# Attention over all pairs: one comparison per head, a copy on another engine, and scatters in two stages

## The chip, the core and the metric

The kernel runs on 1 core of one Trainium2 chip, as one program in which each engine (TensorE as PE, VectorE as DVE, ScalarE as ACT, GpSimd as POOL, SyncE as SP) runs its own list of instructions and meets the others at semaphores. The metric is the device time of one execution in microseconds (us); lower is better. Execution times are medians of several runs; one more execution is recorded by the hardware profiler, and the rows below come from that.

## What is computed

Four graph blocks, each behind a layer norm and a ReLU and added to the input, over 3125 nodes of 128 features and 103125 directed edges (a self loop per node among them). The change touches the second and the third block:

```python
def _gat_layer(h, src, dst, Ws, Wd, a_s, a_d, bias):
    xs = (h @ Ws).reshape(N, H, C)
    xd = (h @ Wd).reshape(N, H, C)
    e = sum(xs * a_s, axis=-1)[src] + sum(xd * a_d, axis=-1)[dst]
    e = jax.nn.leaky_relu(e, 0.2)
    ex = jnp.exp(e - segment_max(e, dst, N)[dst])
    alpha = ex / (segment_sum(ex, dst, N)[dst] + EPS)
    out = segment_sum(xs[src] * alpha[:, :, None], dst, N)
    return out.reshape(N, H * C) + bias            # three layers, H = 4 heads of C = 32

def gcn_conv(feat, src, dst, W, b):                # two of them, then two dense layers
    h = feat * norm_src[:, None]
    agg = segment_sum(h[src], dst, n) @ W          # or h @ W first where W is the narrower way
    return relu(agg * norm_dst[:, None] + b)

h = jnp.maximum(_layernorm(x), 0.0); x = x + _L0_gnn_ref(h, ...)   # attention over relations
h = jnp.maximum(_layernorm(x), 0.0); x = x + _L1_gnn_ref(h, ...)   # three _gat_layer
h = jnp.maximum(_layernorm(x), 0.0); x = x + _L2_gnn_ref(h, ...)   # two gcn_conv
h = jnp.maximum(_layernorm(x), 0.0); x = x + _L3_gnn_ref(h, ...)   # composed attention, edge types
```

## The kernel before

The 3125 nodes are 25 blocks (NB) of 128 rows, in an order sorted by degree (`c.perms[0]`). Ahead of the four graph blocks two sorts of the edges run; each ends in scatters that put one 8-byte payload per edge into a table in device memory (`c.ells`), 128 edges to an instruction, 806 instructions to a sort (`z.filled`). The first sort's scatters stand in the sort itself (L247). The second sort's table, `c.ells[1]`, is read only by the last graph block, so its scatters stand beside other work.

`graph_attention` (L1844) treats a layer as attention over all pairs. For each block of 128 target nodes and each of four heads, a row of 3125 logits is made, with `c.logs` holding the logarithm of the number of edges per pair. POOL gathers one block's rows of `c.logs` into `gat_logs` (L1941), two blocks ahead of need at most. DVE makes the logits in `peaks` (L2110): source part plus own part, the larger of the two branches of the leaky ReLU (`scalar_tensor_tensor`, L2114, in two halves of 1562 and 1563 columns), then the logs added and the row's peak found (L2118). ACT takes the exponential (L2034) in two pieces. PE turns the row in 25 squares (L1987), ACT copies them from PSUM (L2042, seven copies a head), and PE multiplies them with the features into a sum per head (L1993); ACT copies the sum (L2047) and PE turns it into the block's finished rows in PSUM bank 6 (L2002). DVE copies those into `res` (`take`, L2121 to L2123) behind the second head of the next block. Two logit buffers alternate by head, so DVE runs two heads ahead of PE at most (it waits for `turned`).

POOL carries the second sort's scatters in the same loop: a part of 10 or 11 per block behind the block's gather (L1947), from a stage that SP loads (L1927, L1928), over 75 parts (PARTS). POOL's gather of block i waits until the peaks of block i-2 are found. The first layer's first two blocks have no such wait, nor do the first two blocks of a later layer once the layer before has found its peaks, so there POOL runs its scatters one after the other.

`graph_convolution` (L2188) computes the two sums as dense products with `c.counts` (number of edges per pair): 25 loads of 128 rows of counts (SP, L2251) into a ring of four buffers, each multiplied in 14 records of the trace, over seven parts of up to 512 columns (PE, L2281). SP reloads a buffer when PE has released it. POOL scatters x by rows of 512 bytes into a table (`scatter_rows`, L725, 25 instructions), waits for the first convolution's result, and gathers it in the sorted order (L2268, 25 instructions). Between and behind the sums stand evictions by DVE (L2355), small products (L2294, L2300, L2307, L2312), ACT's activations and stores. Every block of code ends with all engines meeting; the next stage begins with SP's store L2705.

Of the kernel before, what the change touches and what calls it, by code (L numbers as in the profile page):

```python
# [5 lines left out]
P = 128  # L6
D = 128
# [21 lines left out]
class Shapes:  # L29
    def __init__(self, nodes, edges, tiles):  # L30
# [5 lines left out]
        self.filled = -(-edges // P)  # L36
        self.steps = tiles // S
# [1806 lines left out]
def graph_attention(nc, top, z, c, a, x, h, res, work):  # L1844
# [13 lines left out]
    PART = -(-z.filled // PARTS)  # L1858
    starts = [n * z.filled // PARTS for n in range(PARTS + 1)]
    REAL = z.nodes  # L1860
    HALF = REAL // 2
    assert EARLY < REAL
    with ExitStack() as ctx:
# [49 lines left out]
        with nc.Block() as block:  # L1913
# [116 lines left out]
            def _(act):  # L2030
# [17 lines left out]

                def heads(layer, i, first=False):
                    for t in range(HEADS):  # L2050
# [4 lines left out]
                        move(n)  # L2055

                for layer in range(LAYERS):
# [22 lines left out]
                    move_sum((layer + 1) * ITEMS - 1, HEADS - 1)  # L2080

            @block.vector
            def _(v):
# [26 lines left out]
                def peaks(i, n, t, k, unused):  # L2110
                    if not unused:
                        v.wait_ge(turned, n * QUADS + (-QUADS))
                    for part in (slice(0, HALF), slice(HALF, REAL)):
                        V.scalar_tensor_tensor(out=logit[t % 2][:, part], in0=source_row[:, t, part],  # L2114
                                               scalar=own[:, bass.ds(i, 1), t:t + 1].rearrange("p a b -> p (a b)"),
                                               in1=low_row[t][:, part], op0=ALU.add, op1=ALU.max)
# [3 lines left out]

                def take(i, n):  # L2121
                    v.wait_ge(out_ready, n + 1)
                    V.tensor_copy(res[:, bass.ds(i, 1), :].rearrange("p a d -> p (a d)"), ps[:, 6, 0:D]).then_inc(out_taken, 1)  # L2123

                def heads(layer, i, k, earlier, first=False):
                    v.wait_ge(logs_in[k], earlier * 16 + (layer * ((NB + 1 - k) // 2) * 16 + 16))
                    for t in range(HEADS):
                        n = i * HEADS + (layer * ITEMS + t)
                        peaks(i, n, t, k, unused=(first and not layer and t < 2))
                        if t == 1 and not first:  # L2130
                            take(i + (-1), i + (layer * NB - 1))

                for layer in range(LAYERS):
# [28 lines left out]
                    take(NB - 1, (layer + 1) * NB - 1)  # L2162
# [25 lines left out]
def graph_convolution(nc, top, z, c, a, x, h, res, work):  # L2188
# [9 lines left out]
    GROUPS = -(-NB // GROUP_OF)  # L2198
    with ExitStack() as ctx:
# [11 lines left out]
        sumT = sb("gcn_sumT", [P, WHOLE])  # L2211
        ps = ctx.enter_context(nc.psum_tensor("gcn_ps", [P, 8, 512], F32))
        weights_in = sem("l2_weights_in")
        norms_ready, roots_ready, norm_out, norm_in = (sem("l2_norms_ready"), sem("l2_roots_ready"), sem("l2_norm_out"),
# [24 lines left out]
        with nc.Block() as block:  # L2239

            @block.sync
            def _(sp):
                for to, of in loads:
# [20 lines left out]
            def _(pool):  # L2264
                scatter_rows(pool, z, c.perms[0], c.table, x, x_out)
# [599 lines left out]
```

## Time and profile before

| | |
|---|---|
| median of 3 runs | 12654.59 us (12653.55 to 12656.44) |
| profiled execution | 12717.77 us |
| its span, first to last instruction | 12715.9 us |
| attention block, of that span | about 7812 to 10397 us |
| its three loops over blocks | 7885 to 8650, 8743 to 9512, 9604 to 10376 us |
| convolution block | about 10419 to 10795 us |
| busy over the whole span: PE, DVE, ACT, POOL | 54%, 58%, 43%, 48% |

In the rows below a line of a timeline has the start in us, the duration in us (of a run of like instructions together), the engine, the line of the kernel, the operation, what is written and read, the count, and in brackets the idle time ahead with what ended it. The names behind "DMA" in such brackets are inferred and at times another semaphore's. A POOL instruction's time is the issue of the transfer, not its landing.

### The profile page before, as it was taken

To read this page: it belongs to the slowest core of one execution; us is meant where nothing else is said; L and a number is where in the kernel's file an instruction comes from. 1 tells how busy PE (TensorE), PEld (TensorE's weight loads), DVE (VectorE), ACT (ScalarE), POOL (GpSimd) and SP (SyncE) were. 2 spreads that over 40 slices of the span, in tenths; PEclk is the share of its full clock that TensorE was granted. 3 is DMA by queue.
4 is the path that set the end of the run, shared out by engine and by line. 5 is a ranking of instruction groups with operands and counts; after the bars stand their busy time and mean duration, and the time that the engine had idled before them with its cause. 6 is when DMAs were issued, how large, how long until landed. Compare 5 with 4: busy or idle time off the path is not lost. (4 is left out here: it accounts for less than half of the span.)

```text
span 12715.9 us, 212700 instructions
## 1 busy us (share of the span) xinstructions
PE 6805.7 (54%) x62098; PEld 5279.0 (42%) x62099; DVE 7383.8 (58%) x20819; ACT 5454.3 (43%) x11558; POOL 6118.4 (48%) x5470
## 2 busy tenths in 40 slices
PE   3222238545444455444444445876777868456655
PEld 2111126434333344333333333554555544355554
DVE  8222288554555545555455556987888961455555
ACT  2000020344444445444444444986886850233332
POOL 1555510215554555545555553874675740555554
PEclk7555555566666666666666667998998989677777
DMA  1000001351111111111111111211111136211211
GB/s 28 20 20 17 14 19 65 111 183 36 36 35 34 36 35 35 36 34 35 35 35 35 35 35 36 58 53 43 52 52 42 52 100 223 37 37 36 36 37 36
DMA packets 409900, 615.72 MB, mean 48 GB/s; under 512 B 266423, under 2 KB 323345, under 8 KB 386089
## 3 DMA queue, kind: packets, MB, share of 16 engines
q0 software_dynamic: 183568, 368.87, 11.9%
q1 hardware_dynamic: 158736, 160.31, 4.0%
q10 hardware_dynamic: 67497, 85.32, 1.9%
q8 instruction: 50, 0.82, 0.0%
q14 instruction: 49, 0.40, 0.0%
HBM read 510.99 MB, written 104.71 MB: 48 GB/s over the span
## 5 line engine op out<-in xcount | busy, mean ns | idle before, releaser
L931 POOL DMA_INDIRECT l_land<-table,l_words x2624 | 2535.3, 966 | 2391.1 <-DVE message L1721 1022.6
L1546 PE MATMUL left_product_ps<-k_w,messageT 128*128 128x128 f32 x5136 | 1100.0, 380 | 2039.4 <-ACT messageT L1585 1754.8
L1546 PEld LDWEIGHTS left_product_ps<-k_w,messageT 128*128 128x128 f32 x5136 | 936.0, 273 | 2239.5 <-ACT messageT L1585 1917.1
L1947 POOL DMA_INDIRECT ell<-gat_stage_pay,gat_stage_at x806 | 1534.6, 1904 | 258.8 <-issue 245.4
L2505 PE MATMUL rel_ps<-relation_parts,hot 128*128 128x128 bf16 x11328 | 1025.2, 258 | 713.2 <-issue 700.6
L2505 PEld LDWEIGHTS rel_ps<-relation_parts,hot 128*128 128x128 bf16 x11328 | 893.3, 119 | 830.2 <-issue 816.4
L931 POOL DMA_INDIRECT l_land<-table_l,l_words x848 | 816.7, 963 | 761.9 <-DVE message L1721 499.4
L2042 ACT COPY gat_probT<-gat_ps 128x512 f32<-128x512 f32 (+1 forms) x2100 | 1019.6, 552 | 243.6 <-PE gat_ps L1987 121.4
L247 POOL DMA_INDIRECT ell<-pay,position x806 | 775.8, 962 | 598.2 <-DVEq L591 338.9
L1601 ACT ACTIVATE weighed<-kept,l_prob 128x128 f32 x3120 | 988.2, 391 | 67.8 <-ACT l_prob L1076 49.0
L1721 DVE TENSOR_TENSOR message<-l_land,rel_ps 128x512 f32<-128x512 f32 x642 | 439.2, 684 | 876.3 <-PE rel_ps L1532 507.1
L1063 DVE CUSTOM_DVE_ANT_0 product<-right,left_now 128x128 f32<-128x128 f32 x3120 | 705.2, 287 | 204.3 <-issue 196.5
L1993 PE MATMUL gat_ps<-gat_probT,h 128*32 128x128 f32 x15000 | 751.3, 288 | 103.2 <-issue 80.7
L1532 PE MATMUL rel_ps<-relation_parts,hotT 128*128 128x256 bf16 x3888 | 802.9, 366 | 5.5 <-issue 4.9
L1729 DVE TENSOR_REDUCE part<-weighed 128x128 f32<-128x1024 f32 x393 | 748.0, 1903 | 0.0
L1585 ACT COPY messageT<-left_turned_ps 128x512 f32<-128x512 f32 x642 | 375.6, 585 | 850.8 <-DMA pair_x_now<-in_x,perm 272.5
L1987 PE MATMUL gat_ps<-ident,gat_logit 128*128 128x128 f32 x3750 | 590.1, 290 | 242.6 <-ACT gat_logit L2034 223.9
L348 ACT CAST coarse<-count (+1 forms) x34 | 40.5, 1192 | 1579.9 <-DVE count L491 1556.5
L1987 PE MATMUL gat_ps<-ident,work 128*128 128x128 f32 x3750 | 594.8, 290 | 183.9 <-ACT work L2034 142.7
L284 PE MATMUL match_ps<-loT 128*128 128x128 f16 x1632 | 247.4, 307 | 779.3 <-DVE loT L529 522.8
L1076 ACT ACTIVATE l_prob<-l_shifted,l_fall 128x9 f32<-128x9 f32 x506 | 154.6, 306 | 1168.3 <-DVE l_fall L1070 1077.9
L2114 DVE SCALAR_TENSOR_TENSOR work<-gat_source_row,gat_own,gat_low_row 128x1562 f32<-128x1562 f32 (+1 forms) x300 | 540.3, 1843 | 108.0 <-PE gat_ps L1987 87.9
(365 smaller groups left out, 15437.3 us busy)
## 6 DMA issues: line engine op xcount, KB each, us to landing
gcn_edges<-counts SPq DMA_DIRECT2D x50, 1600.0 KB
rows<-low_dram SPq DMA_DIRECT2D x34, 1536.0 KB
l_land<-table,l_words POOLq DMA_INDIRECT x2624
counts<-pair_turned_sb ACTq DMA_DIRECT2D x12, 3200.0 KB
logs<-pair_logs ACTq DMA_DIRECT2D x12, 3200.0 KB, 18.2
l_land<-table_l,l_words POOLq DMA_INDIRECT x848
ell<-pay,position POOLq DMA_INDIRECT x806
ell<-gat_stage_pay,gat_stage_at POOLq DMA_INDIRECT x806
```

Source lines behind the costliest of these rows:

```text
L247: pool.indirect_dma_start(c.ells[0][:, :], bass.IndirectOffsetOnAxis(ap=position[:, 0, t:t + 1], axis=0), pay[:, t, :], None).then_inc(pla ...
L931: pool.indirect_dma_start(self.land[:, p, s, :], None, table[:, :], bass.IndirectOffsetOnAxis(ap=self.words[:, p, s, 0:1], axis=0)).then_i ...
L1063: return self.nc.vector.tensor_tensor_reduce(product, rows, own, op0=ALU.mult, op1=ALU.add, scale=-1.0, scalar=0.0, accum_out=self.fall[:, ...
L1532: mm = pe.matmul(rel_ps[:, pair, :].rearrange("p s d -> p (s d)"), hotT[:, k * (H // 2) + j, :], parts[:, t, :, :].rearrange("p s d -> p ( ...
L1546: mm = pe.matmul(right_ps[:, k * H + j, :], messageT[:, k, j, :], k_w[:, :], start=True, stop=True)
L1601: last = nc.scalar.activation(weighed[:, s, :], kept[:, bass.ds(n % 2, 1), s, :].rearrange("p a d -> p (a d)"), ACT.Copy, scale=soft.prob[ ...
L1729: V.tensor_reduce(part[:, :], weighed[:, :, :].rearrange("p s f -> p f s"), AX.X, ALU.add)
L1947: pool.indirect_dma_start(c.ells[1][:, :], bass.IndirectOffsetOnAxis(ap=stage_at[n % 2][:, t:t + 1], axis=0), stage_pay[n % 2][:, t, :], N ...
L1987: mm = pe.transpose(ps[:, q % 4, r * P:(r + 1) * P], logit[t % 2][:, j * P:(j + 1) * P], c.ident[:, :])
L1993: mm = pe.matmul(ps[C * r:C * (r + 1), 4 + t % 2, 0:P], xs[:, 4 * q + r, t * C:(t + 1) * C], probT[:, q % 4 * 4 + r, :], start=(q == 0), s ...
L2042: nc.scalar.copy(probT[:, q % 4 * 4:q % 4 * 4 + rows_of(q), :].rearrange("p r d -> p (r d)"), ps[:, q % 4, 0:rows_of(q) * P]).then_inc(mov ...
L2505: mm = pe.matmul(rel_ps[:, k * H + s, :], hot[:, k, g, s, :], parts[:, g, t, :], start=(g == 0 and t == 0), stop=(g == PARTS - 1 and t == 2))
```

## The change

- `z.dealt` is two thirds of the 806 scatters, 537. `graph_attention` deals out only these over its 75 parts (7 or 8 per block).
- `graph_convolution` places the other 269 (REST) on POOL: 134 (FORMER) between `scatter_rows` and the wait for the first convolution's result, 135 behind the gathers, and POOL waits for all of them to land. Two loads on SP, ahead of the weights, bring their positions and payloads.
- `peaks` does all 3125 columns in one `scalar_tensor_tensor`.
- `take` goes from DVE (behind the second head) to ACT (behind the first head's copies). The layer's last one stands behind `move_sum`, and DVE waits for it.

```diff
+        self.dealt = 2 * self.filled // 3
...
 graph_attention
-    PART = -(-z.filled // PARTS)
-    starts = [n * z.filled // PARTS for n in range(PARTS + 1)]
+    PART = -(-z.dealt // PARTS)
+    starts = [n * z.dealt // PARTS for n in range(PARTS + 1)]
...
 act
+                def take(i, n):
+                    act.wait_ge(out_ready, n + 1)
+                    nc.scalar.copy(res[:, bass.ds(i, 1), :].rearrange("p a d -> p (a d)"), ps[:, 6, 0:D]).then_inc(out_taken, 1)
...
                         move(n)
+                        if t == 0 and not first:
+                            take(i + (-1), i + (layer * NB - 1))
...
                     move_sum((layer + 1) * ITEMS - 1, HEADS - 1)
+                    take(NB - 1, (layer + 1) * NB - 1)
...
 vector, peaks
-                    for part in (slice(0, HALF), slice(HALF, REAL)):
-                        V.scalar_tensor_tensor(out=logit[t % 2][:, part], in0=source_row[:, t, part],
-                                               scalar=own[:, bass.ds(i, 1), t:t + 1].rearrange("p a b -> p (a b)"),
-                                               in1=low_row[t][:, part], op0=ALU.add, op1=ALU.max)
+                    V.scalar_tensor_tensor(out=logit[t % 2][:, 0:REAL], in0=source_row[:, t, 0:REAL],
+                                           scalar=own[:, bass.ds(i, 1), t:t + 1].rearrange("p a b -> p (a b)"),
+                                           in1=low_row[t][:, 0:REAL], op0=ALU.add, op1=ALU.max)
...
-                        if t == 1 and not first:
-                            take(i + (-1), i + (layer * NB - 1))
...
-                    take(NB - 1, (layer + 1) * NB - 1)
+                    v.wait_ge(out_taken, (layer + 1) * NB + 1)
...
 graph_convolution
+    REST = z.filled - z.dealt
+    FORMER = REST // 2
...
+                sp.dma_start(rest_at[:, :], c.position_dram[:, z.dealt:z.filled]).then_inc(rest_in, 16)
+                sp.dma_start(rest_pay[:, :, :], a["payloads"][1][:, z.dealt:z.filled, :]).then_inc(rest_in, 16)
                 for to, of in loads:
...
+                def place(first, end):
+                    for t in range(first, end):
+                        pool.indirect_dma_start(c.ells[1][:, :], bass.IndirectOffsetOnAxis(ap=rest_at[:, t:t + 1], axis=0),
+                                                rest_pay[:, t, :], None).then_inc(rest_out, 16)
+
                 scatter_rows(pool, z, c.perms[0], c.table, x, x_out)
+                pool.wait_ge(rest_in, 32)
+                place(0, FORMER)
                 pool.wait_ge(second_out, 16 * BANKS)
...
+                place(FORMER, REST)
+                pool.wait_ge(rest_out, 16 * REST)
```

## Rows read from the trace of the kernel before

**Rows 1.** Windows: busy us (count) by engine over one loop, granted clock

```profile
7885.00:8650.00 765.00, 602.19 (x7631) 432.75 (x7632) 700.81 (x425) 667.85 (x1191) 538.49 (x273) 0.95 0.18 51
```

**Rows 2.** Timeline of DVE in a quiet stretch of layer 1's loop

```profile
8205.08 3.60 DVE L2114 SCALAR_TENSOR_TENSOR work<-gat_source_row,gat_own,gat_low_row 128x1562 f32<-128x1562 f32 x2
...
8212.14 3.60 DVE L2114 SCALAR_TENSOR_TENSOR gat_logit<-gat_source_row,gat_own,x 128x1562 f32<-128x1562 f32 x2
...
8226.24 0.29 DVE L2123 COPY res<-gat_ps 128x128 f32 x1
```

**Rows 3.** Groups by line: count | busy us, mean ns | idle before

```profile
L2114 DVE SCALAR_TENSOR_TENSOR work<-gat_source_row,gat_own,gat_low_row 128x1562 f32<-128x1562 f32 (+1 forms) x300 | 540.3, 1843 | 108.0 <-PE gat_ps L1987 87.9 <-DMA other_deg<-degree_dram,perm 19.8
...
L2118 DVE CUSTOM_DVE_ANT_0 work<-work,gat_logs 128x3125 f32<-128x3125 f32 x150 | 512.5, 3417 | 17.1
...
L2114 DVE SCALAR_TENSOR_TENSOR gat_logit<-gat_source_row,gat_own,x 128x1562 f32<-128x1562 f32 (+1 forms) x150 | 270.2, 1843 | 48.4 <-DMA other_deg<-degree_dram,perm 31.2 <-PE gat_ps L1987 16.4 <-issue 0.3
...
L2047 ACT COPY gat_sumT<-gat_ps 128x128 f32<-128x128 f32 x300 | 74.1, 247 | 52.0 <-DMA pair_x_now<-in_x,perm 49.1 <-PE gat_ps L1993 2.8
```

**Rows 4.** Timeline of POOL inside the same loop

```profile
8202.76 3.23 POOL L1947 DMA_INDIRECT ell<-gat_stage_pay,gat_stage_at  x1 [0.31 <-issue]
```

**Rows 5.** Timeline of ACT behind a stall in that loop, two heads' starts

```profile
8569.26 1.58 ACT L2034 ACTIVATE gat_logit<-gat_logit,gat_peak 128x1536 f32<-128x1536 f32 x1 [0.32 <-issue]
...
8576.09 1.58 ACT L2034 ACTIVATE work<-work,gat_peak 128x1536 f32<-128x1536 f32 x1
```

**Rows 6.** Timeline of DVE at the ends of layers 1 and 3

```profile
8682.61 0.29 DVE L2123 COPY res<-gat_ps 128x128 f32<-128x128 f32 x1 [35.56 <-PE gat_ps L2002]
...
10383.94 0.29 DVE L2123 COPY res<-gat_ps 128x128 f32<-128x128 f32 x1 [8.54 <-PE gat_ps L2002]
```

**Rows 7.** Timeline of POOL ahead of the first loop

```profile
7829.65 0.97 POOL L1947 DMA_INDIRECT ell<-gat_stage_pay,gat_stage_at  x1 [0.30 <-issue]
...
7839.77 0.96 POOL L1947 DMA_INDIRECT ell<-gat_stage_pay,gat_stage_at  x1 [0.30 <-issue]
```

**Rows 8.** Windows in the first sort, late in a burst of POOL's scatters

```profile
346.00:356.00 10.00, 0.00 (x0) 0.00 (x0) 0.00 (x0) 0.00 (x0) 7.59 (x8) 0.50 0.02 1
```

**Rows 9.** Timeline of DVE behind that burst

```profile
360.43 0.26 DVE L540 TENSOR_TENSOR picked<-looked_ps,hi_hot 128x100 f32<-128x100 f32 x1 [31.51 <-remote]
```

**Rows 10.** Timeline of POOL in the convolutions: row scatters, then gathers

```profile
10453.37 0.96 POOL L725 DMA_INDIRECT table<-x,perm  x1 [0.30 <-issue]
...
10615.09 0.98 POOL L2268 DMA_INDIRECT work<-table_h,perm  x1 [160.76 <-DMA table_h<-res]
...
10645.09 0.94 POOL L2268 DMA_INDIRECT work<-table_h,perm  x1 [0.30 <-issue]
```

**Rows 11.** Timelines of PE, DVE and SP in and behind the convolutions

```profile
10430.08 29.07 PE L2281 MATMUL gcn_ps<-gcn_edges,work 128*128 128x512 f32 x70 [46.18 <-DMA gcn_edges<-counts]
10472.26 110.77 PE L2281 MATMUL gcn_ps<-gcn_edges,work 128*128 128x512 f32 x280 [13.11 <-DMA gcn_edges<-counts]
...
10622.66 137.52 PE L2281 MATMUL gcn_ps<-gcn_edges,work 128*128 128x512 f32 x350 [10.50 <-issue]
...
10583.15 1.29 DVE L2355 TENSOR_TENSOR gcn_sumT<-gcn_ps,gcn_norm_row 128x512 f32<-128x512 f32 x2 [158.69 <-PE gcn_ps L2281]
...
10760.22 3.88 DVE L2355 TENSOR_TENSOR gcn_sumT<-gcn_ps,gcn_norm_row 128x512 f32<-128x512 f32 x7 [147.57 <-PE gcn_ps L2281]
...
10794.39 0.38 SPq L2705 DMA_DIRECT2D table<-x  x1
```

**Rows 12.** Timelines of PE and ACT at the end of layer 1

```profile
8653.73 0.41 PE L1993 MATMUL gat_ps<-gat_probT,h 128*32 128x128 f32 x2
...
8659.51 0.64 PE L1993 MATMUL gat_ps<-gat_probT,h 128*32 128x128 f32 x3 [1.14 <-issue]
...
8665.94 0.58 ACT L2042 COPY gat_probT<-gat_ps 128x512 f32<-128x512 f32 x1 [8.66 <-DMA other_deg<-degree_dram,perm]
8679.99 0.27 ACT L2042 COPY gat_probT<-gat_ps 128x128 f32<-128x128 f32 x1 [13.47 <-DMA other_deg<-degree_dram,perm]
```

More of the change, by code:

```diff
@@ L1857, in graph_attention @@
     PARTS = LAYERS * NB
-    PART = -(-z.filled // PARTS)
-    starts = [n * z.filled // PARTS for n in range(PARTS + 1)]
+    PART = -(-z.dealt // PARTS)
+    starts = [n * z.dealt // PARTS for n in range(PARTS + 1)]
     REAL = z.nodes
-    HALF = REAL // 2
     assert EARLY < REAL
@@ L2119, in peaks @@
                                            scale=-1.0, scalar=3.0e38, accum_out=peak[:, t:t + 1]).then_inc(peak_ready, 1)
-                def take(i, n):
-                    v.wait_ge(out_ready, n + 1)
-                    V.tensor_copy(res[:, bass.ds(i, 1), :].rearrange("p a d -> p (a d)"), ps[:, 6, 0:D]).then_inc(out_taken, 1)
                 def heads(layer, i, k, earlier, first=False):
@@ L2211, in graph_convolution @@
         sumT = sb("gcn_sumT", [P, WHOLE])
+        rest_at, rest_pay = sb("gcn_rest_at", [P, REST], I32), sb("gcn_rest_pay", [P, REST, 2], I32)
         ps = ctx.enter_context(nc.psum_tensor("gcn_ps", [P, 8, 512], F32))
         weights_in = sem("l2_weights_in")
+        rest_in, rest_out = sem("l2_rest_in"), sem("l2_rest_out")
         norms_ready, roots_ready, norm_out, norm_in = (sem("l2_norms_ready"), sem("l2_roots_ready"), sem("l2_norm_out"),
```

## The prediction

> **What bounds the kernel now.** The page's chain of waits stops after a few instructions, so I passed over it. The change touches the three attention loops and the convolutions, so I read the windows of the loops first: in 765 us DVE is busy 701, ACT 668, PE 602, POOL 538 [rows 1]. Three engines share the work so closely that a cut on one soon meets the next. The DVE timeline of a quiet head shows the pace: two L2114 instructions fill 3.60 us, L2118 takes nearly all of the rest, and the next head starts 7.06 after the last; once a block L2123 (0.29, some 0.2 until the next starts) adds to it [rows 2, 3]. A block is 4 x 7.06 + 0.2 = 28.4 us with DVE busy from end to end, so **DVE sets the quiet block**. ACT's own floor is 6.83 per head, seen where it restarts behind a stall [rows 5].
>
> Quiet blocks are not everything. DVE also idles ahead of L2114, 108.0 and 48.4 us in its two largest groups, 156 us over three layers, in waits for PE [rows 3]. And at the end of layer 1 DVE waits 35.56 us for the last block where at the end of layer 3, with no POOL work queued, it waits 8.54 [rows 6]. In the first case POOL runs 22 scatters without pause. The scatters' own price is 0.96 plus 0.30 between two: 8 steps from 7829.65 to 7839.77, 1.265 us each [rows 7]. What their bursts do to others is the question of this change: late in the first sort's burst of 48 such scatters PE and DVE do nothing at all in 10 us [rows 8], and DVE's wait for PE that ends behind it is 31.51 long [rows 9].
>
> **The attention's part.** (i) DVE. The two L2114 of 1562 and 1563 columns (1843 ns each) become one of 3125. Its bounds are L2118's 3417 ns for 3125 columns and the pair's 3.60 [rows 2, 3]; it is one instruction of two inputs like L2118, so I take 3.47 and a head of 6.93. L2123 goes from DVE (0.20). A block saves 4 x 0.13 + 0.20 = 0.7 at most. ACT takes a copy of 128x128 from PSUM, for which L2047 is the row (247 ns) [rows 3]: 4 x 6.83 + 0.24 = 27.56 for ACT against 4 x 6.93 = 27.72 for DVE. The copy stands behind move(n) of the next block's first head; its wait (out_ready) was met ahead of that move's last piece, behind it on ACT is the second head's exponential, and PE's next write to bank 6 waits for it; DVE no longer does. With two engines within 0.2 us of each other some hand-over stays, so I take 0.6 of the 0.7: 72 blocks x 0.6 = 43, and 2 at the layers' ends: **45 us (0 to 53)**. Merging costs POOL something: inside a head each of its DMA instructions ends only where a DVE instruction has ended (3.23 us for what costs 0.96 alone) [rows 4]. DVE has 12 such ends per block now, for 10.75 scatters and a gather; after the change 8, for 7.16 and a gather. POOL falls behind by 0.16 per block, under 4 instructions per layer.
>
> The Trainium skill (SBUF — State Buffer, Who interferes with whom) has DVE and GpSimd share a port pair as an exclusive lock, held through an instruction, and a DVE instruction with two SBUF inputs contend with a GpSimd read. The trace agrees: the 3.23 us [rows 4].
>
> (ii) Bursts at the layers' ends. About 8 fewer scatters at each of two (10 us each) and 7 fewer ahead of layer 1's first heads (9): **29 us (0 to 29)**. (iii) The waits inside loops. A third of the scatters goes, so I take a third of 156: **52 us**, between all of it and a loss of 15 (POOL's new lag, four instructions at the end of each layer, 3 x 4 x 1.265). Sum **126 us** (bounds -15 and 238; I expect 45 to 200).
>
> **The convolutions' part.** 269 scatters: 134 on POOL behind the row scatters, whose last ends at 10454.33, then the wait for second_out and the 25 gathers (10615.09 to 10646.03), then 135, and the block ends when they have landed [rows 10]. Two more loads on SP ahead of the counts, 0.43 us each, cost 0.9.
> - *POOL's queue alone.* 10454.6 + 134 x 1.265 = 10624; the gathers start 9 us late, end at 10656, 135 x 1.265 = 171 make 10827, and 10 for DVE's locks and the landing 10837. The next stage's first store stands at 10794.39 [rows 11]: **+43 us**, with nothing else disturbed. POOL, which waited for the sums, becomes their end.
> - *With late signals.* The bursts' effect, looked at instruction by instruction, is less on PE than on those that wait for PE. In the end of layer 1 PE goes on in pieces: 2, 4, 2, 4, 1 and 3 matmuls from 8653.73 to 8660.15, 2.5 per us; ACT's copies of finished banks come 8.66 and 13.47 us late [rows 12]. The sums run 350 matmuls in 137.52 us, 2.55 per us [rows 11]: PE could about keep that. But after each sum the evictions are a chain of DVE, PE and ACT, 31.9 us from 10583.15 to the gathers, 34.2 from 10760.22 to the store [rows 10, 11]. I take their pace in a burst from the layers' ends: 8.54 us of work took 35.56, so 0.24 [rows 6]. The former burst ends at 10625; by then 42 x 0.24 = 10 of 32 are done, and the gathers come at 10647 (+31), ending at 10678. The latter burst ends at 10855 with its landing. PE's second sum ends at 10647 + 145 = 10792; of the last 34.2 us 59 x 0.24 = 14 fit beside the burst, 20 follow: 10871, **+76 us**. This I take. Bounds: 43, and 323 if PE stood through both bursts: 152 us from 10472, where the first sum resumes behind the norms, to 10624, and 171 [rows 11].
>
> **Rivals.**
> - *Main case, 0.38:* DVE and ACT come late, PE goes on. 12654.6 + 76 - 126 = **12605**.
> - *A, 0.22: the convolution's bursts disturb nobody.* 12654.6 + 43 - 126 = **12572**. For it: 25 row scatters at the same 1.265 ran beside 70 matmuls of the first sum, 29.07 us without a gap [rows 10, 11]. Against it: those carry 512 bytes per row, these 8, and the stretches that stall all have small payloads.
> - *B, 0.30: slower, since PE starves too.* A counts load waits until PE has released one of four buffers. A buffer is 14 matmuls, 5.5 us; three of them are 16.5, less at most 7 for the load (loads keep pace with PE, so 5.5 at most, and some 1.5 to land): 9.5 us of slack. ACT's 8.66 is inside it, so is most of what a short burst does; the first sort's burst has DVE waiting 31.51 us on PE [rows 9], and these bursts are three times longer. At 31.5 four buffers take 31.5 + 12.5 = 44 instead of 22, and PE keeps half its pace: 76 of the first sum's last 111 us [rows 11] are done when its burst ends, so it ends at 10660, 77 late; in the second burst PE does 85 of the 113 us that the gathers' time leaves; with what follows the whole is +164. At the pace of 0.24 it is +245. 12654.6 + 164 - 126 = 12693, or 12774: **about 12730**. It decides where SP's wait for PE comes over 9.5 us late.
> - *D, 0.10: POOL becomes the loops' bound.* Eight openings a block for 8.16 instructions: 8.16 x 3.47 = 28.3 us a block, as now, and the stalls stay. Only (ii) is left: 12654.6 + 76 - 29 = **12702**. Against it: a block of slack between a gather and its use.
>
> By the Trainium skill (SBUF — State Buffer, same section) DMA never contends with a compute engine, and PE and ACT never wait on anyone; by that rule it would be case A, 12572. ACT's 13.47 us in the burst speaks against it here [rows 12].
>
> **How the numbers follow.** The profiled run took 12717.77 us, 63 above the median of 12654.59; stalls in it are perhaps a little long, so the terms are differences from that run put to the median. 0.2% is 25 us, about what a measurement can tell from none. The main case is faster by 50 us; its gain can lie from 45 to 200, its cost from 43 to 102 (102 where nothing of the evictions fits beside a burst), so of its 0.38 I give 0.30 to faster, 0.06 to no difference, 0.02 to slower. A: 0.20, 0.02, 0. B: 0.01, 0.05, 0.24. D: 0, 0.03, 0.07. Sum 0.51, 0.16, 0.33. The main case alone would reach from 12545 to 12675. The range takes in A, most of B and D: 12545 to 12790.
>
> **What would show it.** (i) L2114 x300 at about 3.47 us, quiet heads at 6.93 to 6.97, a block at 27.7 to 27.9; L2123's copy on ACT at 0.25. Wrong if blocks stay at 28.3 with POOL's gathers late (D). (ii) Waits at the ends of layers 1 and 2 of about 25 us. (iii) Waits in the loops of about 110 us. Convolutions: the first sum ending near 10583 of today's count, gathers some 31 us later than now, the store 76 later, PE's second sum without long gaps. In A the evictions take their 32 and 34 us beside the bursts; in B PE waits on gcn_edges inside the sums, and SP's loads come long after the last matmul of a buffer. What would make it wrong above all is the size of what a long burst of 8-byte scatters does to signals: no row has 134 in one run.

## The result: slower by 1.1%, and where the time went

The changed kernel takes 12788.5 us (median of 6 runs, 12777.39 to 12800.51) against 12654.07 of the kernel before (median of 6, 12633.8 to 12664.15): ratio 1.011, interval 1.0097 to 1.0123. That is 134 us slower where 50 faster was forecast, and close to the upper end of the range.

Its profiled execution took 12775.65 us. Two stages changed, and they changed against each other. Measured from the first load of a stage on SP to the first load or store of the next:

| stage | before (first profile) | before (second profile) | after |
|---|---|---|---|
| attention | 2607.0 | 2510.4 | 2397.1 |
| convolutions | 375.2 | 374.5 | 681.1 |

The two ends of the convolutions in the changed kernel, SP's timeline, to be read against the store in [rows 11]:

```profile
10170.59 0.33 SPq L2247 DMA_DIRECT2D gcn_rest_at<-position_dram  x1
...
10851.65 0.38 SPq L2720 DMA_DIRECT2D table<-x  x1
```

The attention gained 113 us by one profile and 210 by the other, the convolutions lost 306. Of the two profiles of the kernel before, the first was 97 us longer in just the attention (the second one stands among the experiments). By the execution times, which leave 134 of the 306, the attention gained about 172.

**The attention, near the forecast.** The groups by line of the changed kernel (count, then busy us and mean ns, then the idle time ahead), to be read against [rows 3], with the convolutions' matmuls and scatters in the same list:

```profile
L2120 DVE SCALAR_TENSOR_TENSOR work<-gat_source_row,gat_own,gat_low_row 128x3125 f32<-128x3125 f32 x150 | 521.3, 3476 | 1.4
...
L2296 PE MATMUL gcn_ps<-gcn_edges,work 128*128 128x512 f32 (+1 forms) x700 | 344.0, 630 | 311.3 <-issue 226.4 <-DMA gcn_edges<-counts 85.0
...
L2120 DVE SCALAR_TENSOR_TENSOR gat_logit<-gat_source_row,gat_own,gat_low_row 128x3125 f32<-128x3125 f32 x75 | 260.7, 3476 | 17.0 <-PE gat_ps L1987 10.9
L2120 DVE SCALAR_TENSOR_TENSOR gat_logit<-gat_source_row,gat_own,x 128x3125 f32<-128x3125 f32 x75 | 260.4, 3472 | 0.4 <-issue 0.3
L2273 POOL DMA_INDIRECT ell<-gcn_rest_pay,gcn_rest_at x269 | 258.5, 961 | 110.0 <-issue 110.0
...
L2051 ACT COPY res<-gat_ps 128x128 f32 (+1 forms) x75 | 20.1, 268 | 1.9 <-PE gat_ps L2002 1.9
```

The merged comparison takes 3476 ns, 3.47 was taken. The idle time ahead of it is 1.4 + 17.0 + 0.4 = 19 us, where L2114 had 165 in its three groups in the first profile of the kernel before, 156 of them in the two of [rows 3], and 63 in the second. About 110 were forecast. ACT's copy takes 268 ns. The DVE timeline of a quiet stretch, against [rows 2]:

```profile
8204.12 3.48 DVE L2120 SCALAR_TENSOR_TENSOR work<-gat_source_row,gat_own,gat_low_row 128x3125 f32<-128x3125 f32 x1
...
8211.05 3.47 DVE L2120 SCALAR_TENSOR_TENSOR gat_logit<-gat_source_row,gat_own,x 128x3125 f32<-128x3125 f32 x1
...
8218.02 3.48 DVE L2120 SCALAR_TENSOR_TENSOR work<-gat_source_row,gat_own,gat_low_row 128x3125 f32<-128x3125 f32 x1
...
8225.17 3.48 DVE L2120 SCALAR_TENSOR_TENSOR gat_logit<-gat_source_row,gat_own,gat_low_row 128x3125 f32<-128x3125 f32 x1
...
8232.16 3.48 DVE L2120 SCALAR_TENSOR_TENSOR work<-gat_source_row,gat_own,gat_low_row 128x3125 f32<-128x3125 f32 x1
```

The four heads of a block take 6.93, 6.97, 7.15 and 6.99 us now (8204.12 to 8232.16), so a quiet block takes 28.04 us. It took 28.41 before, and 27.7 to 27.9 were forecast: about 0.37 us a block was saved, not the 0.6 that was taken. In the head of 7.15 DVE stands idle for some 0.15 us, once a block, mostly until PE has released the buffer. At the end of layer 1, the row that answers to [rows 6]:

```profile
8573.75 0.26 DVE L2165 TENSOR_TENSOR gat_inverse<-gat_denom 128x100 f32<-128x100 f32 x1 [26.15 <-ACT res L2051]
```

The wait is 26.15 us; about 25 was forecast.

**The convolutions not as forecast.** PE's timeline of the second sum, against the unbroken 137.52 us in [rows 11]:

```profile
10515.13 27.93 PE L2296 MATMUL gcn_ps<-gcn_edges,work 128*128 128x512 f32 x67 [10.76 <-issue]
10543.73 0.59 PE L2296 MATMUL gcn_ps<-gcn_edges,work 128*128 128x512 f32 x1 [0.67 <-issue]
10546.56 0.27 PE L2296 MATMUL gcn_ps<-gcn_edges,work 128*128 128x128 f32 x1 [2.24 <-issue]
10549.36 0.37 PE L2296 MATMUL gcn_ps<-gcn_edges,work 128*128 128x128 f32 x1 [2.53 <-issue]
10552.16 1.01 PE L2296 MATMUL gcn_ps<-gcn_edges,work 128*128 128x512 f32 x1 [2.43 <-issue]
10554.95 1.01 PE L2296 MATMUL gcn_ps<-gcn_edges,work 128*128 128x512 f32 x1 [1.79 <-issue]
```

PE runs 67 matmul records without a gap, 27.93 us, beside POOL's 25 gathers. The latter 135 scatters begin at 10538.65 behind them. Five us later, after 29 transfers in a row, PE falls to one record every 2.80 us. It stays there until 10728, five us behind the start of the last scatter. A window from that stretch (columns as in [rows 1]):

```profile
10550.00:10600.00 50.00, 16.02 (x18) 5.18 (x18) 0.00 (x0) 0.00 (x0) 38.04 (x40) 0.50 0.33 37
```

18 records in 50 us, 0.36 per us, where the sum needs 2.55. The granted clock is 0.50 in that window, the lower of its two levels (1.2 GHz); PE is busy for 16 of the 50 us. PE's waits in the convolutions (total us, times, longest):

```profile
PE gcn_ps L2296 <- issue: 226.4, 110, 10.8
PE gcn_ps L2296 <- DMA gcn_edges<-counts: 85.0, 4, 47.4
```

110 waits that the profile can put down to nothing make 226.4 us, and 85.0 are for the counts. The group of the kernel before, to be read against L2296 above:

```profile
L2281 PE MATMUL gcn_ps<-gcn_edges,work 128*128 128x512 f32 (+1 forms) x700 | 277.4, 560 | 69.8 <-DMA gcn_edges<-counts 59.3 <-issue 10.5
```

So some 216 us more are waits without a shown cause (226.4 against 10.5), 26 are later counts (85.0 against 59.3), and 67 are records that take longer themselves (344.0 against 277.4). Together they are 309, within 3 of the whole. The evictions behind the sums cost nothing more: from 10475.36, the start of the first eviction, to the gathers at 10507.31 are 32.0 us, where 31.9 stood before.

### The profile page after: what moved, and what is told of

The parts are those of the page before. It is cut to its first block and busy times, and to the rows that moved or that the text cites. A ratio compares the mean times of both kernels' runs of the same rounds, so it can differ in the third digit from the quotient of the medians.

```text
span 12773.9 us, 212406 instructions
## 1 busy us (share of the span) xinstructions
PE 6810.3 (53%) x62098; PEld 5274.8 (41%) x62099; DVE 7338.7 (57%) x20444; ACT 5463.4 (43%) x11633; POOL 6573.2 (51%) x5470
## 5 line engine op out<-in xcount | busy, mean ns | idle before, releaser
L1947 POOL DMA_INDIRECT ell<-gat_stage_pay,gat_stage_at x537 | 1627.5, 3031 | 178.2 <-issue 163.3
L1993 PE MATMUL gat_ps<-gat_probT,h 128*32 128x128 f32 x15000 | 710.6, 281 | 24.9 <-issue 13.3
L1533 PEld LDWEIGHTS rel_ps<-relation_parts,hotT 128*128 128x128 bf16 x3888 | 514.5, 132 | 153.1 <-issue 9.1
```

The lines of the kernel that those rows point to most:

```text
L1533: mm = pe.matmul(rel_ps[:, pair, :].rearrange("p s d -> p (s d)"), hotT[:, k * (H // 2) + j, :], parts[:, t, :, :].rearrange("p s d -> p ( ...
L1947: pool.indirect_dma_start(c.ells[1][:, :], bass.IndirectOffsetOnAxis(ap=stage_at[n % 2][:, t:t + 1], axis=0), stage_pay[n % 2][:, t, :], N ...
L1993: mm = pe.matmul(ps[C * r:C * (r + 1), 4 + t % 2, 0:P], xs[:, 4 * q + r, t * C:(t + 1) * C], probT[:, q % 4 * 4 + r, :], start=(q == 0), s ...
```

## The experiments

The theory I went in with: engines come late in a burst because their instructions do, so straight-line code on PE starves (theory 1). Its rivals: signals or data come late; PE itself is held whatever it runs; small payloads are the cause, or any transfer that POOL issues. The runs were made on several chips, on which the kernel before takes 12435 to 12655 us, so each time is given as a difference from the kernel before on the same chip, and stages are taken from one profile each. The convolutions' stage varies little: 371 to 376 us in every run without added transfers.

**The scatters left out.**

```diff
-                place(0, FORMER)
...
-                place(FORMER, REST)
-                pool.wait_ge(rest_out, 16 * REST)
```

> The changed kernel without its 269 scatters in the convolutions; their two loads stay, and a third of the last block's edges is therefore missing. Both theories: the convolutions take again what they took before, 375 us from SP's first load to the next stage's store where the changed kernel takes 681, so the time falls by about 306 from 12788 to 12482 (12465 to 12500). If the convolutions stay above 400 us, the cost comes from something other than the scatters.

Measured: 12327.42 against 12511.70, ratio 0.9852 (0.9835 to 0.9869), 184 us below the kernel before. SP's timeline, the two ends of the convolutions:

```profile
10038.50 0.33 SPq L2247 DMA_DIRECT2D gcn_rest_at<-position_dram  x1
...
10414.14 0.38 SPq L2717 DMA_DIRECT2D table<-x  x1
```

375.6 us: the two loads cost nothing, the whole 306 us are the scatters. By the two ratios the scatters cost 1.011 - 0.985 = 0.026 of 12654, some 325 us, and the rest of the change is worth about 185.

**Rows of 512 bytes instead of 8, and gathers instead of scatters.**

```diff
...
-    pool.indirect_dma_start(c.ells[1][:, :], bass.IndirectOffsetOnAxis(ap=rest_at[:, t:t + 1], axis=0),
-                            rest_pay[:, t, :], None).then_inc(rest_out, 16)
+    pool.indirect_dma_start(c.wide[:, :], bass.IndirectOffsetOnAxis(ap=rest_at[:, t:t + 1], axis=0),
+                            c.ident[:, :], None).then_inc(rest_out, 16)
```

> The 269 scatters go, with the same indices, to another table in rows of 512 bytes instead of 8; the edges they carried are missing from the last block. Theory 1 as first stated, small payloads make the burst harmful: the convolutions come near the queue's own time, 375 + 43 = 418 us, time about 12525. Rival, any scatters that POOL issues back to back do it: 681 us or more, time 12788 or above.

```diff
...
+    pool.indirect_dma_start(rest_pay[:, t, :], None, c.ells[1][:, :],
+                            bass.IndirectOffsetOnAxis(ap=rest_at[:, t:t + 1], axis=0)).then_inc(rest_out, 16)
```

> The 269 scatters of 8 bytes are replaced by 269 gathers of 8 bytes from the same places; the edges are missing from the last block. If writes are what clogs, the convolutions come to about 418 us and the time to 12525; if small pieces in either direction do it, 600 to 700 us and 12710 to 12800.

Measured: 676.5 and 676.9 us for the convolutions, ratios 1.0083 (1.0061 to 1.0105) and 1.0094 (1.0073 to 1.0116). A window in the first burst of each, the wide rows first:

```profile
10100.00:10150.00 50.00, 16.51 (x18) 4.86 (x18) 0.00 (x0) 0.00 (x0) 37.80 (x41) 0.52 0.34 118
```

```profile
10130.00:10180.00 50.00, 16.26 (x18) 5.18 (x18) 0.00 (x0) 0.00 (x0) 37.81 (x41) 0.50 0.24 66
```

18 records in 50 us in both, as with the scatters of 8 bytes. Neither the size of a piece nor its direction matters. My main argument against case A, that the harmful bursts all have small payloads, was a coincidence of this kernel.

**The first sum in a loop.**

```diff
-                sums(0, work)
...
+                    with pe.Fori(0, (NB - 1 - RING_OF) // RING_OF) as g:
+                        for k in range(RING_OF):
+                            pe.wait_ge(edges_in[k], g * 16 + 32)
+                            one(k, rows[:, k, :], False, False)
...
+                first_sum(work)
```

> The changed kernel, but the first sum's matmuls run in a hardware loop of four buffers per turn instead of 25 times in a line (in the loop the first operand is always one of the first eight blocks of rows, so the sum is another one). Theory 1, PE's instructions come late in a burst because straight-line code must be fetched: in the loop nothing has to be fetched, PE's matmuls stand at 0.4 us each again as far as the counts have arrived, the first sum ends 60 to 140 us earlier, time 12650 to 12730. Theory 2, the signals between the engines or PE's data come late: the loop changes nothing, 12780 to 12800.

Measured: ratio 1.0083 (1.0062 to 1.0105), the convolutions 697 us, the first sum 318 us from the stage's start where the changed kernel took 305. PE's timeline inside the loop:

```profile
10186.72 0.59 PE L2303 MATMUL gcn_ps<-gcn_edges,work 128*128 128x512 f32 x1 [1.80 <-issue]
10189.51 1.01 PE L2303 MATMUL gcn_ps<-gcn_edges,work 128*128 128x512 f32 x1 [2.21 <-issue]
10192.32 1.01 PE L2303 MATMUL gcn_ps<-gcn_edges,work 128*128 128x512 f32 x1 [1.79 <-issue]
```

2.8 us again. Theory 1 expected the sum 60 to 140 us shorter; that it is not speaks against it, but the loop's body holds 28 matmuls, so a smaller one was tried.

**A probe of PE's pace.** 24 matmuls on resident data, into a free bank, in the middle of the first burst:

```diff
+                        if n == PROBE_AT:
+                            with pe.Fori(0, 12) as _i:
+                                probe()
+                            for _ in range(6):
+                                probe()
+                            with pe.Fori(0, 6) as _i:
+                                probe()
```

> The changed kernel with 24 more matmuls into an unused PSUM bank in the middle of the first burst, none of which waits for anything: 12 in a loop of one matmul per turn, 6 in a line, 6 in such a loop again. A matmul is two records. Theory 1, instructions come late because they have to be fetched: the loops of one matmul need no fetch, their records stand 0.4 to 0.6 us apart, the six in a line 2.8 us apart. Theory 2, PE itself is held up in the burst whatever the code: all stand about 2.8 us apart, and the probe takes some 130 us. Theory 3, waits for data or signals: all stand 0.4 us apart.

Measured in one execution. PE's timeline at the probe's start, and at the passage from the first loop (24 records) to the line (12):

```profile
10146.48 7.94 PE L2298 MATMUL gcn_ps<-gcn_edges,work 128*128 128x512 f32 x14 [3.07 <-issue]
10156.30 0.59 PE L2298 MATMUL gcn_ps<-gcn_edges,work 128*128 128x512 f32 x1 [1.88 <-issue]
10159.10 1.01 PE L2298 MATMUL gcn_ps<-gcn_edges,work 128*128 128x512 f32 x1 [2.21 <-issue]
...
10181.64 1.01 PE L2298 MATMUL gcn_ps<-gcn_edges,work 128*128 128x512 f32 x1 [1.79 <-issue]
10183.75 1.01 PE L2298 MATMUL gcn_ps<-gcn_edges,work 128*128 128x512 f32 x1 [1.10 <-issue]
10186.54 1.01 PE L2298 MATMUL gcn_ps<-gcn_edges,work 128*128 128x512 f32 x1 [1.78 <-issue]
```

The first seven turns of the loop, 14 records, take 7.94 us. From 10156.30 on the records come 2.1 to 3.6 us apart, mostly 2.80, in the loop of one matmul and in the line alike, with no wait for data or a signal in the code. The DMA queues that moved anything from 10156 to 10200 (packets, MB, share of 16 engines' time):

```profile
q1 hardware_dynamic: 960, 3.28, 66.1%
q0 software_dynamic: 1120, 0.04, 3.9%
```

The two queues that the profile names "instruction" carry 100 packets in the whole execution and none here, though 16 records ran 2.8 us apart, ten in the loop and six in the line. The same holds for 10600 to 10700 of the changed kernel, where PE ran 36 records of straight-line code. So neither waited for code that these queues bring: **theory 1 falls**, and so do late signals and late data as the cause of this pace. PE itself is held. That the probe's 100 us cost only 13 (694 us for the convolutions where 681 stood without it) fits: PE gets little else done until the burst ends. By the Trainium skill (Runtime: NRT & Kernel Launch, Instruction fetch mechanics) straight-line code is fetched ahead, and a taken branch costs where its target lies outside what is held. By that rule a loop of one matmul has its code at hand and, were late code the cause, should have gone on as in its first seven turns; it didn't.

**The same small pieces on another queue.**

```diff
-                place(0, FORMER)
...
+                for t in range(FORMER):
+                    act.dma_start(c.spots[t, :, 0:2], rest_pay[:, t, :], allow_slow_non_contiguous=True).then_inc(rest_out, 16)
```

> The changed kernel with 134 transfers of 128 pieces of 8 bytes issued by ACT on its own hardware queue beside the first sum, and no scatters of POOL; a third of the edges is missing from the last block. If many small pieces on the DMA engines are the cause, the first sum's matmuls slow down as in the changed kernel (2.8 us apart) and the block takes over 450 us. If it is POOL's way of issuing, they stay 0.4 us apart and the convolutions take 375 to 390 us.

Measured in one execution. The convolutions take 376.9 us. Timelines of ACT's queue and PE, then the window of the first sum:

```profile
10070.90 124.62 ACTq L2335 DMA_DIRECT2D spots<-gcn_rest_pay  x134
...
10123.13 110.48 PE L2294 MATMUL gcn_ps<-gcn_edges,work 128*128 128x512 f32 x280 [13.89 <-DMA gcn_edges<-counts]
```

```profile
10123.00:10233.00 110.00, 109.87 (x278) 51.04 (x279) 0.00 (x0) 0.00 (x0) 0.00 (x0) 0.97 0.97 337
```

134 transfers of 128 pieces in 124.62 us, denser than POOL's. They were issued up to 10195.52, so beside the first 72 of the 110.48 us in which PE runs 280 records without a gap. In these 72 us alone PE runs 179 records, 2.5 per us, and the DMA engines move 347 GB/s. Pieces of 8 bytes on the DMA engines harm nobody here; what POOL issues does. Whether that lies in POOL's work, in its queue or in the indirect addressing, which ACT's transfers don't have, this run doesn't separate.

**One scatter at a time.**

```diff
+                        if t > 0:
+                            pool.wait_ge(rest_out, 16 * t)
```

> The changed kernel, but POOL waits before each of the 269 scatters until the one before has landed. It gives the time from issue to landing: 3 to 5 us per scatter, so 134 take 400 to 670 us where they took 170, and the time rises by 500 to 1000 us. If the harm is the density of scatters, PE's matmuls stand 0.4 us apart through the whole first sum and no long waits remain inside it; if any POOL transfer in flight slows PE, they stay at 2.8 us.

Measured in one execution: 13256.13 us, 821 above the kernel before. POOL's and PE's timelines beside the first sum:

```profile
10096.38 0.96 POOL L2275 DMA_INDIRECT ell<-gcn_rest_pay,gcn_rest_at  x1 [8.00 <-DMA ell<-gcn_rest_pay,gcn_rest_at]
10105.04 0.96 POOL L2275 DMA_INDIRECT ell<-gcn_rest_pay,gcn_rest_at  x1 [7.71 <-DMA ell<-gcn_rest_pay,gcn_rest_at]
...
10166.33 59.37 PE L2298 MATMUL gcn_ps<-gcn_edges,work 128*128 128x512 f32 x154 [0.62 <-DMA gcn_edges<-counts]
```

A scatter takes some 8 us from issue to the next one beside the counts' loads (957.0 us over 265 waits, 3.6 each on average). PE is not held, and the first sum ends 174 us after the stage's start, 10 later than in the kernel before. So the hold comes with dense scatters, not with any POOL transfer under way.

**At most eight, at most 24 under way.**

```diff
+                        g = t // 4
+                        if t % 4 == 0 and g >= 2:
+                            pool.wait_ge(rest_out[g % 2], 16 * 4 * (g // 2))
...
```

> The changed kernel, but POOL places the 269 scatters in groups of four on two semaphores by turns, and waits ahead of a group until the group before the last has landed, so that at most eight are under way. Theory 2a, what holds PE up is a backlog of scatters: PE's records stay 0.4 us apart, a landing takes 4 to 8 us, so the queue runs at about 1.3 us per scatter, the convolutions take 418 to 480 us, and the time is 80 to 140 us below the kernel before. Theory 2b, it is POOL's issuing itself at that rate: PE's records stand 2.8 us apart again as far as POOL is not slowed, the convolutions take 600 us or more, and the time is at or above the kernel before.

> The same with groups of twelve, at most 24 under way. By theory 2a with a threshold above 24 the convolutions take about 420 us; with one between 8 and 24 they lie between 420 and 680; by theory 2b they take 650 to 690 us as in the changed kernel.

Measured: ratios 1.0138 (1.0112 to 1.0164) and 1.0164 (1.013 to 1.0197), the convolutions 661.6 and 667.2 us. These are theory 2b's numbers, but in the first sum the loss has another cause. With eight under way PE's timeline in the first sum (two buffers of 14 records), then in the second sum:

```profile
10357.40 7.20 PE L2300 MATMUL gcn_ps<-gcn_edges,work 128*128 128x512 f32 x14 [3.07 <-DMA gcn_edges<-counts]
10367.54 7.25 PE L2300 MATMUL gcn_ps<-gcn_edges,work 128*128 128x512 f32 x14 [2.95 <-DMA gcn_edges<-counts]
...
10587.67 1.01 PE L2300 MATMUL gcn_ps<-gcn_edges,work 128*128 128x512 f32 x1 [1.79 <-issue]
10590.47 1.01 PE L2300 MATMUL gcn_ps<-gcn_edges,work 128*128 128x512 f32 x1 [1.79 <-issue]
```

A buffer in the first sum takes 7.2 us with its records together: PE isn't held there, and yet the stage gained 20 us only. In the second sum the scatters land fast enough that 18 follow 25 gathers almost without a pause (2.09 us once), and PE is held until 10603, four us behind the last of the 18. With 24 under way POOL doesn't pause for more than 1 us in the second sum until 10704, and a window there says:

```profile
10600.00:10700.00 100.00, 33.51 (x36) 10.37 (x36) 0.00 (x0) 0.00 (x0) 75.93 (x80) 0.50 0.34 50
```

36 records beside 80 scatters in 100 us, 2.8 us apart as in the changed kernel, though 24 at most are under way. So a backlog isn't needed, of more than 24 here and of more than eight in the other run: **theory 2a falls**, and PE is held where POOL issues at full pace. Back to eight under way, the window of the first sum:

```profile
10277.00:10482.00 205.00, 139.02 (x278) 61.67 (x279) 0.00 (x0) 0.00 (x0) 80.60 (x84) 0.80 0.98 173
```

The DMA share is 0.98 at 173 GB/s; a window of 110 us in the run with ACT's queue had 0.97 at 337. **There is a second harm:** beside POOL's scatters, 84 in these 205 us, the counts arrive at half their rate, and PE waits for them (204.0 us in 33 waits over both sums). The changed kernel has it as well: from 10210 to 10246, in its first burst, 111 GB/s stand beside a DMA share of 0.90. How either is brought about in the chip these runs don't show.

**The attention's parts.** First all scatters in the changed attention:

```diff
-        self.dealt = 2 * self.filled // 3
+        self.dealt = self.filled
...
-                place(0, FORMER)
...
-                place(FORMER, REST)
```

> The changed attention (one comparison per head, ACT takes the rows) with all 806 scatters in it and the convolutions as before. If POOL's instruction ends only where a DVE instruction ends, 8 openings a block are too few for 11.75 instructions: DVE must wait for POOL about 3.75 x 1.265 = 4.7 us a block, 72 blocks, so 250 to 350 us slower than the kernel before. If the openings don't bind, only the DVE gain is left: 40 to 60 us faster than before.

Measured: ratio 1.0191 (1.0166 to 1.0215), 252 us slower, the attention 2748.5 us. DVE's waits (total us, times, longest):

```profile
DVE gat_logit L2120 <- DMA gat_logs<-logs,perm: 175.0, 26, 11.9
DVE gat_logit L2120 <- issue: 93.1, 11, 14.4
```

DVE waits for POOL's gathers, as the counted openings said. With all 806 scatters in the attention the merge doesn't pay.

Then the comparison in two instructions, without the moved scatters:

```diff
+                    for part in (slice(0, REAL // 2), slice(REAL // 2, REAL)):
+                        V.scalar_tensor_tensor(out=logit[t % 2][:, part], in0=source_row[:, t, part],
...
-                place(0, FORMER)
...
-                place(FORMER, REST)
```

> The changed kernel without the 269 scatters (a third of the last block's edges is missing) and with the comparison in two instructions of 1562 and 1563 columns again. What differs from the run with the scatters left out is only the merge: 72 blocks x 4 x 0.13 = 37 us by my sum, so 130 to 160 us below the kernel before where that run was 184 below. If most of the gain came from the merge, this run lies 0 to 60 below the kernel before; if from fewer scatters and ACT's copy, 150 to 184.

Measured: ratio 0.9932 (0.9907 to 0.9958), 100 us below the kernel before, the attention 2413.5 us where the run with the scatters left out took 2393.5. The two ratios differ by more than these 20 us of the stage; their chips differed too, and I go by the stage. The comparison's largest group, to be read against [rows 3]:

```profile
L2121 DVE SCALAR_TENSOR_TENSOR work<-gat_source_row,gat_own,gat_low_row 128x1562 f32<-128x1562 f32 (+1 forms) x300 | 540.2, 1843 | 4.5 <-PE gat_ps L1987 2.4 <-DMA other_deg<-degree_dram,perm 2.1
```

Its idle time is 4.5 us with two pieces as well. It was 108.0 in the first profile of the kernel before and 46.1 in the second: the stalls went with the scatters, not with the merge.

Last three runs. The kernel before again, all scatters with only the copy on ACT, and the same with three pieces:

```diff
+                    for part in (slice(0, REAL // 3), slice(REAL // 3, 2 * REAL // 3), slice(2 * REAL // 3, REAL)):
...
```

> The kernel before, for a second profile of it: its attention stage took 2605 us in the first one. If that profile was long by chance, this one is 2540 or shorter, and the gain of the change in the attention is nearer to 150 than to 210 us; if it is 2580 to 2630, the gain is 190 to 230.

> The same with the comparison in two instructions as before; the one difference from the kernel before is ACT's copy. By my sum it gains 72 x 0.2 = 14 us and nothing more: 0 to 40 us below the kernel before, its stage 2570 to 2605 us. If it falls by over 100, ACT's copy was the part of the change that paid.

> All 806 scatters in the attention, the convolutions as before, ACT takes the finished rows, and the comparison in three instructions per head, so that DVE has 16 ends per block instead of 12 for POOL's 11.75 instructions. It costs DVE about 0.13 us per head, 37 us in all, less 14 for the copy that went to ACT. If the lack of openings is what costs the kernel before its stalls, its stage of 2605 us falls to 2440 to 2520 and the time to 80 to 160 below the kernel before. If the number of scatters beside the loop is what costs, it stays at 2600 to 2640, within 0.3% of the kernel before.

Measured: the kernel before took 12569.44 us in that one execution, its attention by SP's timeline

```profile
7757.89 0.35 SPq L1917 DMA_DIRECT2D gat_bias<-in_gat_b  x1
...
10268.27 0.82 SPq L2244 DMA_DIRECT2D w<-in_w  x2
```

2510.4 us, shorter than the 2540 I had set as the limit: the first profile was long. The group of [rows 3] in this second profile:

```profile
L2114 DVE SCALAR_TENSOR_TENSOR work<-gat_source_row,gat_own,gat_low_row 128x1562 f32<-128x1562 f32 (+1 forms) x300 | 540.3, 1843 | 46.1 <-PE gat_ps L1987 29.1 <-DMA other_deg<-degree_dram,perm 9.7 <-issue 7.3
```

With the copy on ACT alone the attention takes 2489.8, and the time ratio is 0.9995 (0.9974 to 1.0015), no difference. With three pieces it takes 2602.8, ratio 1.0067 (1.004 to 1.0093). That is 113 us above two pieces, where 37 were forecast for DVE; with stalls that vary by 97 us between two executions, one profile each doesn't explain the rest. More openings don't help, so with two pieces POOL doesn't seem to lack them; what costs is the number of scatters beside the loop.

So the stage's steps, each between two single profiles, are: copy on ACT 2510.4 to 2489.8, 21 us; a third of the scatters away, to 2413.5, 76; the merge, to 2393.5, 20. Versions with all scatters in the attention vary by far more than 21 us, and the time ratio shows no gain by the copy, so that step stands only on the quiet block of layer 1: 28.41 us before, 28.24 with the copy on ACT, 28.04 with the merge, over 72 blocks 12 and 14 us. The 76 are borne out by the ratios of the two runs, 0.9995 and 0.9932, about 80 us. The ten profiles of the changed attention with two thirds of the scatters lie between 2389.3 and 2397.1, so the merge's 20 are clear of that spread. None of the versions that compute the whole is faster than the kernel before by more than its interval.

## Why the prediction was wrong, step by step

- **The step that failed** is the one that I chose between two rows: "I take their pace in a burst from the layers' ends" with "PE could about keep that", +76 us. PE's 2.5 matmuls per us at the end of layer 1, six to thirteen us into a burst [rows 12], were taken for a pace that would do. But the row was itself of a slowed PE. The same line one head earlier in the kernel before:

```profile
8646.68 1.06 PE L1993 MATMUL gat_ps<-gat_probT,h 128*32 128x128 f32 x26
```

That is 26 matmuls in 1.06 us, ten times the pace. In the convolutions' bursts PE keeps 0.36 per us. The path was wrong as well: the term priced late evictions behind the sums, and these took 32.0 us as before, while the sums, which were to go on, took all of the loss. The term measured +306, next to the upper bound of 323, which was "if PE stood through both bursts". The window that showed nothing in 10 us late in a burst [rows 8] was the row nearest to this case, a burst of 48 beside 134, and I took it for an effect on those that wait for PE.

- **Case A fell.** The 25 row scatters beside 70 matmuls [rows 10, 11] were harmless, but not because they carried 512 bytes; the wide rows show it. When a burst begins to harm stays open: in the changed kernel PE was held after 29 transfers in a row in the second burst, after some 83 in the first, and in the kernel before at the end of layer 1 already six us into one. The Trainium skill (SBUF — State Buffer, Who interferes with whom) says that PE and ACT never wait on anyone. The pace probe doesn't agree with that as far as POOL's scatters go, 2.8 us a record without a wait or missing data; whether the SBUF's ports have part in it no run shows. By that rule the time was to be 12572, and 12788.5 was measured.
- **Case B had the sign and part of the cause.** Its time of 12693 to 12774 is near 12788. Its mechanism, buffers released late to SP, isn't what the probe shows. Counts that arrive late are part of it, as the second harm: 26 us in the changed kernel, 145 in the run with eight under way (204.0 against 59.3). That its time came close is luck in part.
- **POOL's queue** was right in its price, 1.265 us per scatter. But POOL didn't become the stage's end: it waited 119.30 us for the first sum ahead of the gathers, and its last scatter, issued at 10723.61, was 128 us ahead of the store.
- **Two loads on SP** cost no more than forecast: 375.6 us with them, 374.5 to 375.2 without.
- **(i) DVE and ACT** were right in mechanism (3.476 us for the comparison) but too large: a quiet block fell from 28.41 to 28.04 us, 72 x 0.37 = 27 us, where 43 were taken. The 0.1 a block that was taken off for the hand-over was too little: heads of 7.15 and 6.99 us stand beside 6.93 and 6.97. The stage's steps, 21 + 20, are near the 45 only by the noise of the first.
- **(ii) and (iii)** together were forecast at 81 us (29 + 52), and the step from 806 to 537 scatters in two pieces gave 76. The waits at the layers' ends went from 79.1 to 60.4 in sum, as forecast. The waits ahead of the comparison were not cut by a third but nearly all gone: 165 or 63 us before, by profile, and 19 after. That the sum came out near is luck, two errors that offset each other: the first profile showed more waits than the second, and far more than a third went. By the first profile the attention gained 210, by the second 113, by the changed kernel's time 306 - 134 = 172, by the run with the scatters left out about 185; the 126 that was taken is below the last two, which lie inside the 45 to 200. The kernel before has stalls that differ from one execution to the next, the changed one hardly any.
- **Case D fell:** a block takes 28.04 us, less than its 28.3 though more than the 27.9 forecast, and the stalls it kept are gone, with 8 openings for 8.16 instructions. That openings bind is shown where 11.75 instructions meet 8.

So the gain was inside its range and above the value taken, and the price of the moved scatters was four times the value taken: 306 - 113 = 193 by the second profile, 306 - 210 = 96 by the first, and the measured 134 lies between.

## What to carry to other kernels

Price a transfer that is moved by the densest and longest stretch of its kind in the trace, not by the nearest one in place: 25 in a row and 134 in a row were different things. Read a pace against what the same line does undisturbed before it is called enough: 2.5 per us looked like what was needed, and was a tenth of 26 in 1.06 us. Where an engine's time is said to be free, look at what its neighbours did beside it the last time it was busy for so long. And take a second profile before a gain in waits is counted: the attention of one execution was 97 us longer than that of another, on the same kernel.

## What the runs showed of the hardware

- While POOL issues indirect transfers back to back for long (0.96 us each, 0.30 between), TensorE starts one matmul record per 2.80 us, in straight code and in a loop of one matmul, on resident data, with nothing moved on the instruction queues. Scatters of 8 bytes, of 512 bytes and gathers of 8 do the same (18 records in 50 us each), and so do scatters of which at most 24 are under way (36 records in 100 us). Beside the 25 gathers ahead of the second burst it didn't happen, nor with scatters 8 us apart.
- POOL's indirect transfers inside the attention's heads end one to a DVE instruction (3.23 us for what costs 0.96 alone [rows 4]); with 8 DVE instructions a block for 11.75 transfers DVE waits 175.0 us for POOL's gathers.
- Beside POOL's scatters at one in 2.4 us (84 in 205) the large loads came at 173 GB/s with the DMA engines shown busy at 0.98, where 337 GB/s stood beside ACT's transfers. Those, at one in 0.93 us and with as many pieces each, took nothing from the loads.
- What in the chip links POOL's issuing with PE's pace stays open; no run here separates POOL's own work from the handling of its queue or from the indirect addressing.
